# Query and key terms in another order in memory, value loads in two halves

**Profiler page.** How to read it: one execution, slowest core, us unless ns; L and a number is a source line. 1 busy time by engine, 2 the same in 40 slices (tenths; PEclk the granted TensorE clock), 3 DMA queues, 4 the chain that set the end, 5 groups by cost and what they waited for, 6 DMA issues and landing times. The chain is left out here.

```text
span 4407.1 us, 161595 instructions
## 1 busy us (share of the span) xinstructions
PE 3323.5 (75%) x52286; PEld 2354.1 (53%) x52286; DVE 2329.0 (53%) x3853; ACT 2165.3 (49%) x4973; POOL 1269.7 (29%) x4161
## 2 busy tenths in 40 slices
PE   4318778868887887778787878787888736999965
PEld 1105455546555555555455545555566413888855
DVE  2145476547555754665476557555765445333322
ACT  1106556646655665556555656565677512233310
POOL 1004344324433433343334334433444200000000
PEclk9999889988898898889888988898999857999987
DMA  2423333433343343334433433343332185676779
GB/s 73 110 67 96 106 95 93 116 103 90 92 116 98 89 102 103 97 93 106 107 94 83 116 102 94 88 115 102 96 78 44 43 163 174 136 157 144 158 178 290
DMA packets 808450, 485.06 MB, mean 110 GB/s; under 512 B 550521, under 2 KB 787450, under 8 KB 802458
## 3 DMA queue, kind: packets, MB, share of 16 engines
q1 hardware_dynamic: 748322, 408.07, 38.2%
q10 hardware_dynamic: 59360, 67.44, 5.2%
HBM read 264.58 MB, written 209.19 MB: 108 GB/s over the span
## 5 line engine op out<-in xcount | busy, mean ns | idle before, releaser
L556 POOL COPY Ksel<-Kexp 96x128 int32 x3136 | 929.5, 338 | 1652.4 <-PE ps L1184 1502.8
L919 DVE TENSOR_REDUCE Mx<-ps 128x2 f32<-128x512 f32 x1568 | 1058.1, 687 | 522.3 <-PE ps L1162 516.6
L768 ACT ACTIVATE Pr<-ps 128x1024 f32<-128x1024 f32 x784 | 800.0, 1020 | 1077.0 <-PE ps L1184 928.7
L1182 PE MATMUL ps<-Qbd,Ksel 96*128 96x128 bf16 x6272 | 896.2, 232 | 22.5 <-issue 22.0
L1184 PE MATMUL ps<-MT,each 84*128 84x128 bf16 x6272 | 896.9, 232 | 0.0
L689 ACT ACTIVATE Vsel<-Vpx 64x72 f32 x3136 | 815.5, 260 | 135.1 <-DMA Vpx<-v_dram 66.0
L1162 PE MATMUL ps<-Ksel,Qbd 96*128 96x256 bf16 x3136 | 647.4, 290 | 119.0 <-POOL Ksel L556 109.9
L1182 PEld LDWEIGHTS ps<-Qbd,Ksel 96*128 96x128 bf16 x6272 | 658.6, 105 | 106.5 <-issue 97.0
L1184 PEld LDWEIGHTS ps<-MT,each 84*128 84x128 bf16 x6272 | 659.6, 105 | 100.3 <-issue 92.7
L1201 PE MATMUL ps<-Pr,Vsel 128*9 128x64 f32 x25088 | 536.3, 230 | 151.5 <-ACT Vsel L689 98.5
L1201 PEld LDWEIGHTS ps<-Pr,Vsel 128*9 128x9 f32 x25088 | 391.1, 95 | 345.8 <-issue 345.4
(11 more groups left out here) (169 smaller groups left out, 3556.0 us busy)
## 6 DMA issues: line engine op xcount, KB each, us to landing
q_dram<-Pq SPq DMA_DIRECT2D x336, 112.0 KB
k_dram<-Pk SPq DMA_DIRECT2D x336, 112.0 KB
Kexp<-k_dram ACTq DMA_DIRECT2D x112, 336.0 KB
Qbd<-q_dram SPq DMA_DIRECT2D x224, 168.0 KB, 3.9
Vpx<-v_dram ACTq DMA_DIRECT2D x112, 252.0 KB
s_dram<-S SPq DMA_DIRECT2D x8, 2048.0 KB, 7.2
Sin<-s_dram SPq DMA_DIRECT2D x64, 256.0 KB, 5.3
z_dram<-Zs SPq DMA_DIRECT2D x128, 128.0 KB, 2.4
```

The source lines that it names most:

```text
L556: nc.gpsimd.tensor_copy(dst[:, w, :, k, :], src[:, :, bass.ds(win[k] * (PX // 2), PX // 2)])\
L768: nc.scalar.activation(Pr[k][:].rearrange("q c p h x -> q (c p h x)"), ps[:, ST0 + 2 * k:ST0 + 2 * k + 2, :].rearrange("q a b -> q (a b)") ...
L919: nc.vector.tensor_reduce(Mx[u % 2][:, 2 * half:2 * half + 2, w], ps[:, half, :].rearrange("q (p k) -> q p k", p=2), AX.X, ALU.max).then_i ...
L1182: mm(out, Ksel[u % 2][:, w, p, 2 * c:2 * c + 2, :].rearrange("r k x -> r (k x)"), query(u, w, p), start=True, stop=False)
```

**Timings so far.**

- time, median of 3 runs: 4403.12 us (4397.91 to 4411.85)
- the profiled execution, its own time: 4408.9 us
- its span, first to last instruction: 4407.1 us
- PE, DVE, ACT, POOL busy: 75%, 53%, 49%, 29% of the span
- first score, last exponential of the attention loop: 318.35 us, 3490.2 us
- stores of query terms, of key terms: 336 and 336, 112.0 KB each
- value loads: 112, 252.0 KB each
- SP's queue, ACT's queue: packets' time as a share of 16 engines: 38.2%, 5.2%

**Computes.**

```python
xw = xh.reshape(N, NWIN, hh, NWIN, ww, C).transpose(0, 1, 3, 2, 4, 5).reshape(N, P2, hh, ww, C)
qkv = xw @ qkv_w + qkv_b
...
lepe = jax.lax.conv_general_dilated(v_full, lepe_w, (1, 1), 'SAME', feature_group_count=DIM, ...)
...
logits = qd * SCALE @ jnp.swapaxes(kd, -1, -2)
topk_logit, r_idx = jax.lax.top_k(logits, TOPK)
kv_sel = kv_pix[jnp.arange(N)[:, None, None], r_idx]
...
attn = jnp.einsum('npqhd,npkhd->nphqk', qh * SCALE, kh)
attn = jax.nn.softmax(attn, axis=-1)
out = jnp.einsum('nphqk,npkhd->npqhd', attn, vh).reshape(N, P2, w2, DIM)
```

**Change tried.** In memory the terms of a query or key stood by group of heads (4), term (6), channel and pair of heads (32 runs). Now they stand by group, channel (8), term (6), pair of heads (4). One term of a part, which was 4 blocks of 32 runs, is now 32 blocks of 4 runs. The loads read the same number of rows and runs, with channel ahead of term; queries and keys alike, so the rows of the contraction are the same in another order. The value load becomes two transfers, one for partitions 0 to 63 and one for 64 to 127, each of 64 rows without the broadcast, and the holds count twice as many.

```diff
-        q_dram = nc.dram_tensor("q_dram", (duos, NWIN, 4, len(TERMS), HD * HP, ROW), BF16).ap()
-        k_dram = nc.dram_tensor("k_dram", (duos, 4, len(TERMS), HD * HP, TOKENS), BF16).ap()
+        q_dram = nc.dram_tensor("q_dram", (duos, NWIN, 4, HD, len(TERMS), HP, ROW), BF16).ap()
+        k_dram = nc.dram_tensor("k_dram", (duos, 4, HD, len(TERMS), HP, TOKENS), BF16).ap()
...
             def store_q(e, i):
                 hold(sp, "sp", q_part2, e * NWIN + i + 1)
                 for n, (part, _) in enumerate(TERMS):
-                    sp.dma_start(q_dram[at(e), i, :, n].rearrange("a b c x -> (a b) c x"), Pq[:, part, :])\
+                    sp.dma_start(q_dram[at(e), i, :, :, n].rearrange("a b d p x -> (a b d) p x"), Pq[:, part, :])\
                         .then_inc(q_stored, 16)
...
             def store_k(e, i):
                 hold(sp, "sp", k_part2, e * NWIN + i + 1)
                 for n, (_, part) in enumerate(TERMS):
-                    sp.dma_start(k_dram[at(e), :, n, :, i * ROW:i * ROW + ROW].rearrange("a b c x -> (a b) c x"),
+                    sp.dma_start(k_dram[at(e), :, :, n, :, i * ROW:i * ROW + ROW].rearrange("a b d p x -> (a b d) p x"),
                                  Pk[i % 2][:, part, :]).then_inc(k_stored[i % 2], 16)
...
                                  q_dram[at(d), u % NWIN, 2 * m + h2]
-                                 .rearrange("a t (d p) (w x) -> (a t d) (p w) x", p=HP, x=PX))\
+                                 .rearrange("a d t p (w x) -> (a d t) (p w) x", x=PX))\
...
-                              k_dram[at(e), 2 * b:2 * b + 2, :, :, i * ROW:i * ROW + ROW]
-                              .rearrange("a b t (d p) x -> (a b t d) p x", p=HP)).then_inc(k_loaded[b], 16)
+                              k_dram[at(e), 2 * b:2 * b + 2, :, :, :, i * ROW:i * ROW + ROW]
+                              .rearrange("a b d t p x -> (a b d t) p x")).then_inc(k_loaded[b], 16)
...
             def load_v(e, b, i):
                 hold(act, "act", vt_stored, (e * NWIN + i + 1) * 16)
-                act.dma_start(Vpx[b][:, i * NWIN:i * NWIN + NWIN].rearrange("q w h e -> q (w h e)"),
-                              v_dram[at(e), b, :, i * NWIN * WIN_F:(i + 1) * NWIN * WIN_F].broadcast_to([2, PX, NWIN * WIN_F]))\
-                    .then_inc(v_loaded[b], 16)
+                for half in range(2):
+                    act.dma_start(Vpx[b][PX * half:PX * half + PX, i * NWIN:i * NWIN + NWIN].rearrange("q w h e -> q (w h e)"),
+                                  v_dram[at(e), b, :, i * NWIN * WIN_F:(i + 1) * NWIN * WIN_F].rearrange("a q f -> (a q) f"))\
+                        .then_inc(v_loaded[b], 16)
...
-                            hold(act, "act", v_loaded[1], d * (16 * NWIN) + 16 * NWIN)
+                            hold(act, "act", v_loaded[1], d * (32 * NWIN) + 32 * NWIN)
...
-                            hold(act, "act", v_loaded[0], e * (16 * NWIN) + 16 * NWIN)
+                            hold(act, "act", v_loaded[0], e * (32 * NWIN) + 32 * NWIN)
```

More of the change, by code:

```diff
@@ L730, in _ @@
             load_v(0, 1, 0)
-            act.wait_ge(v_loaded[0], 16 * NWIN)
+            act.wait_ge(v_loaded[0], 32 * NWIN)
             act.wait_ge(idx_stored[0], 16)
```

**Forecast.** Attention-loop waits on stores and value loads confined to few DMA engines were taken as the bound. From 4408.9 us, 334 came off in the loop and 24 ahead of it: 4051, or 4045 as median; range 3960 to 4160.

**After the run.** The kernel now needs 9.3% less time.

The changed kernel takes 3996.24 us (median of four runs, 3988.77 to 4004.70) against 4402.38 of the kernel before on the same chip: ratio 0.9075, 95% interval 0.905 to 0.9101. The forecast was 4045, so the gain is 406 us where 358 were expected.

A forecast was written before the change was run, and what follows sets the result against it.

The forecast's parts named there:

- Stores and the outermost count: Key stores: engines kept busy go from 4.3 to 16; six take about 2 us, not 7.5, SP's issue 3.4.
- Vt, slots 2 to 4: Attention loop: the wait for Vt's store goes, slots become like the clean one, 4.2 us each, 12.7 a pair.
- VH, slots 7 and 8: Attention loop: the VH wait of 8.8 us falls to at most 0.5; slots gain 10.6 and 8.1 us.
- Value loads, slots 5 and 12: Attention loop: halves land sooner, 1.5 us left of ACT's 10.42 us wait; slots gain 14.3 and 5.3 us.
- The choice of 47 a pair: Attention loop: gain taken between 37 and 51 us a pair, nearer the slots; 7 x 47 + 5 = 334.
- a lower bound (37): Attention loop: PE's own waits, 281 us less value waits that stay, give 258 us, or 37 a pair.
- The last pair's 5 us: Last pair, slot 5: one value-load wait like the others, counted as 5 us gained.
- Ahead of the loop: Before attention: first VH comes sooner, gain 20 to 28 us, 24 taken.
- the border store: Ahead of the loop: its issue and landing take 2 to 5 us instead of 18.4, some 13 gained.
- no further late thing took the place: Rival for the loop: PE finds the next late thing, such as POOL's gather of keys; 4253 us, chance 0.12.
- SP's issue was not dearer: Slower rival: issues with 32 outer steps cost more and SP becomes the bound; 4780 us at 2.18 each, chance 0.03.
- the second rival: Value loads: the halves bring nothing, slots 5 and 12 keep 19.6 us a pair; 4187 us, chance 0.04.

The follow-up runs named there:

- The third order: Changed kernel with one term stored as 8 blocks of 16 runs, value loads still in halves: 3996.01 us, ratio 0.9071 to the kernel before.
- the one load: Changed kernel with each value load as one transfer of 128 different rows, no repeat, no halves (output not the reference's): 3968.27 us, ratio 0.9025.
- The run with the rows first: Changed kernel with VH loaded before window indices and query loads ahead of the loop, eighth border store in the first row: 3966.96 us, ratio 0.902.

**Why the prediction was right, and what it missed.**

The direction and the mechanism of the whole change were right, every named wait went or shrank to little, and 3996 lies in the range. The forecast is 49 us too high, and what was given to each part by itself did not hold. Point by point:

- **Stores and the outermost count:** right. 0.58 in place of 0.27, limited by SP's issue, at 0.558 us median (0.564 taken). The third order and the one load bear out the count. (The dearest issue on record was not the 2.18 us of the earlier trace rows, which has query stores only: key stores, L345, reached 4.0 before the change.)
- **Vt, slots 2 to 4:** 12.7 expected, 15.6 measured. The slot called clean was not: in it PE waited 1.3 us for DVE's normalisation behind the sums through memory, and it takes 24.26 now with the same PE busy time (22.64; 22.61 before). The cause given was half of it: key stores ahead of Vt, but also the value loads. The step itself was loose: with SP's issue as the slower side 7.5 - 3.4 = 4.1 us come off, not 5.5, and that would not have covered the wait of 5.3.
- **VH, slots 7 and 8:** 10.6 and 8.1 expected, 9.6 and 6.8 measured. At the earlier trace rows's place at most 0.5 us was to be left, and 2.67 are: six issues take 4.32 us, not 3.4, and VH lands 6 us after its issue, not 2.8 to 4.8. The clock in slots 7 and 8 is at 0.89 and 0.86 where above 0.95 was announced. In slot 7 PE's clock falls to the lower level at 1920.30 us, in PE's wait of 2.80 us for the key remainder that this VH wait holds up; in slot 8 it falls at 1951.02, just after 1.1 us of waiting for window keys and in 1.4 of waiting for POOL's gather. Slot 10, which was never long, has 0.93.
- **Value loads, slots 5 and 12:** 14.3 and 5.3 expected, 11.9 and 5.7 measured. The hold is nearly gone (11.1 us in the loop, 122.1 before). Slot 5 keeps 1.8 us more than with one load of 128 rows.
- **The choice of 47 a pair:** the mis-sized term. 51 from the slots was near to their 49.6; the 5.1 us of the other slots, above all 6 and 13, were left out; and the way down to 47 went by a lower bound (37) that counts PE's waits and not the clock that comes back with them. The seven pairs gain 389.5 us, or 55.6 each, and 7 x (55.6 - 47) = 60 us is what the profiled loop gained beyond the forecast. The last pair's 5 us measured 6.9. (The terms of the range's lower end add up to 3978, not 3975.)
- **Ahead of the loop:** 24 expected, 18.1 measured. The second VH wait gives 3.6 (a little under 4 expected). Of the 15.0 us at the first tap the query loads give 3.4, not 6.4, and the border store gives 5.4, not 13 (from the end of the query loads to VH's issue there are 12.95 us in place of 18.4); the rest is 3.3 from the earlier key stores, of which I had counted nearly nothing, and 2.9 from VH's own landing. The step that failed said that a border store lands in 2 to 5 us once the key stores are out of the way. The runs of one part show otherwise: with only the key stores out of the way VH goes out 6.5 us later than before, and with only the value loads changed 10.3 us earlier. What it stands behind are the query loads in SP's queue, which share their engines with ACT's loads. So 18.1 came near to 24 in part by luck, through the value loads, to which nothing was given here. The run with the rows first shows it: VH, ahead of these, lands in time, and the transfers behind them are late in its place.
- **The two parts as separate terms:** the sum treated them as such, and the full change's time doesn't tell. The runs of one part alone do: 34.7 and 34.1 us a pair against 54.7 for both. Added up as separate, the terms came within 11 us for the stores alone (4138 against 4148), but 76 too high for the halves alone (4213 against 4137). (Both start from the measured 3996.) The whole came out right because each wait was counted once, whichever part removes it; the split between the parts was not tested by it.
- **Rivals:** no further late thing took the place (POOL's gather costs PE 119.6 us, 101.7 before); the halves did bring something, 152 us beyond the stores; SP's issue was not dearer. The rule of the Trainium skill behind the second rival (DMA: Bandwidth & Descriptors, "Rules for kernel authors": use one transfer over all partitions, not two halves) is right where it applies: one load of 128 different rows is some 20 us better than the halves, and key loads gain nothing by halves. It does not apply to a load that begins with a repeat of two, where the halves brought 152 us beyond the stores.

**What to carry to other kernels.**

Look at the outermost count of every transfer on a busy queue, a repeat by broadcast among them, and put the larger one outside; the number of runs and bytes needs no change. The gain is not in the transfer alone: what shares its few engines, on another queue too, is late with it, so two such transfers must be costed together, since mending either brings part of the same time. When a wait ahead of a stage goes, look at what else is in flight at that moment before counting the next landing at its usual price.

**What the runs showed of the hardware that was not expected.**

- A load of 128 different rows is issued in 0.363 us by ACT; the same bytes with a repeat of two take 1.07, and each of two halves 0.54.
- A store with 32 outer blocks is issued in the same time as one with 4: 0.558 and 0.564 us.
- A transfer on SP's queue was slowed by loads on ACT's queue that kept 2.1 engines busy: the store of Vt landed in 6.1 us (median) with them and in 3.6 without, the key stores being the same.
